# The order of the first loads and the waits ahead of the first norm, in a two-layer kernel on eight cores

## The diff under test

The identity `id16` is loaded ahead of x and counts on `c_ld` first; the sync engine waits for it, issues the other seven constants behind x, and waits for all eight before the fence. VectorE and ScalarE no longer wait for constants, TensorE waits for the identity alone, and GpSimd waits for the second group of x. Each step of the norm waits for its own group of x, as before.

```diff
@@ init_dve
         v.memset(onesf[:], 1.0).then_inc(c_ms, 1)
-        v.wait_ge(c_ld, 16 * 8)
+        v.drain()
 
     def init_sp(sp):
+        sp.dma_start(id16[:], ident16[:, :]).then_inc(c_ld, 16)
         for g in range(4):
             sp.dma_start(bass.AP(x0_all, 4 * g * D, [[NTT * D, 128], [D, 4], [1, D]]),
                          bass.AP(xin.tensor, 512 * g * D, [[D, 128], [128 * D, 4], [1, D]])
                          ).then_inc(x_ld[g], 16)
-        for srct, dst in ((mask_in[0], mask16[0]), (mask_in[1], mask16[1]), (ident16, id16),
-                          (identf, idf), (eye3, eye3_sb),
-                          (tri_le32, trile32), (tri_ge32, trige32), (bqkv, bias_sb)):
+        sp.wait_ge(c_ld, 16)
+        for srct, dst in ((mask_in[0], mask16[0]), (mask_in[1], mask16[1]), (identf, idf),
+                          (eye3, eye3_sb), (tri_le32, trile32), (tri_ge32, trige32),
+                          (bqkv, bias_sb)):
             sp.dma_start(dst[:], srct[:, :]).then_inc(c_ld, 16)
-
-    def init_wait(eng):
-        eng.wait_ge(c_ms, 1)
-        eng.wait_ge(c_ld, 16 * 8)
-
+        sp.wait_ge(c_ld, 16 * 8)
+
+    def init_pe(pe):
+        pe.wait_ge(c_ms, 1)
+        pe.wait_ge(c_ld, 16)
+
+    def init_act(a):
+        a.wait_ge(c_ms, 1)
+
+    def init_pool(g):
+        g.wait_ge(c_ms, 1)
+        g.wait_ge(x_ld[1], 16)
@@ the program of each engine
-            init_wait(pe)
+            init_pe(pe)
             ln_pe(pe, 0)
-            init_wait(a)
+            init_act(a)
             ln_act(a, 0)
-            init_wait(g)
+            init_pool(g)
             attn_first_pool(g)
```

## What the kernel has to compute

```
# x: (8, 2048, 1024); one sequence on each core
xn = layernorm(x)                                   # the stage of the change
x  = x + attention(xn, Wq, bq, Wk, bk, Wv, bv, Wo, bo) + spiking_ffn(xn, W_fc, W_proj)
xn = layernorm(x)
x  = x + mamba_both_directions(xn, ...) + moe(xn, ...)
```

## Where the time went without the edit

| | us |
|---|---|
| time, median of 3 (lowest, highest) | 4041.82 (4041.41, 4046.14) |
| the profiled execution, its own time | 4045.88 |
| its span, slowest core (core 0) | 4044.3 |
| spans of the other cores | 3976.9 to 4024.5 |
| norm's first sums on VectorE, core 0 | 32.21 |
| first work behind the first fence, core 0 | 85.70 |

### Its profile

How to read it: one execution, slowest core, us unless ns; L and a number is a source line. 1 busy time by engine, 2 the same in 40 slices (tenths; PEclk the granted TensorE clock), 3 DMA queues, 4 the chain that set the end, 5 groups by cost and what they waited for, 6 DMA issues and landing times.

```text
span 4044.3 us, 66700 instructions; the slowest of 8 cores (3976.9 to 4044.3 us)
## 1 busy us (share of the span) xinstructions
PE 3307.3 (82%) x23020; PEld 1740.9 (43%) x23020; DVE 1396.5 (35%) x2152; ACT 1552.9 (38%) x3377; POOL 441.9 (11%) x577
## 2 busy tenths in 40 slices
PE   3988888999998249996777699747689899999499
PEld 1444444444443225553334355423334555555244
DVE  4311111134545722224555122247722222222122
ACT  3487888621120513334656333347721122222000
POOL 1450000010010331001000000000000000000011
PEclk9998999999999569997989899878889999999799
DMA  6489999134453154647776356565453677775763
GB/s 155 128 100 113 113 113 109 21 58 79 68 80 58 68 168 127 147 132 183 178 175 173 73 131 148 142 175 156 132 172 123 229 258 258 255 253 188 255 204 140
DMA packets 337375, 590.06 MB, mean 146 GB/s; under 512 B 87072, under 2 KB 232096, under 8 KB 320416
## 3 DMA queue, kind: packets, MB, share of 16 engines
q0 software_dynamic: 62512, 284.87, 36.4%
q1 hardware_dynamic: 274544, 300.92, 23.3%
HBM read 554.66 MB, written 223.61 MB: 192 GB/s over the span
## 4 chain that ended last, share of the span: by engine, by line
PE 67%; DMA 11%; ACT 7%; issue 5%; DVE 5%; SPq 2%; POOL 1%; POOLq 1%; another core or an unknown queue 1%; DVEq 1%; ACTq 0%
PE pb L1871 12%; PE pb L1105 6%; PE pb L1885 6%; PE pb L2020 6%; PE pb L897 5%; PE pb L1093 5%; PE pb L885 5%; DMA ydram<-yT 4%; PE pb L680 3%; PE pb L1128 3%; PE pb L695 2%; PE pb L655 2%; ACT L L1455 2%; PE pb L1613 2%; PE pb L737 1%
## 5 line engine op out<-in xcount | busy, mean ns | idle before, releaser
L804 ACT ACTIVATE Ebuf<-pb 128x512 bf16<-128x512 f32 x1024 | 512.5, 694 | 173.8 <-PE pb L680 172.3
L1898 ACT ACTIVATE moe_s<-pb 128x384 bf16<-128x384 f32 (+1 forms) x176 | 89.7, 509 | 614.2 <-PE pb L1871 548.7
L1455 ACT ACTIVATE L<-pb,lbias 128x128 bf16<-128x128 f32 x1024 | 278.8, 390 | 48.4 <-PE pb L1372 47.5
L2020 PE MATMUL pb<-wp,yT_all 128*128 128x512 bf16 x1024 | 223.4, 382 | 54.6 <-DMA yT_all<-ydram 54.6
L1093 PE MATMUL pb<-wzb,xn 128*128 128x512 bf16 x1024 | 250.9, 390 | 19.6 <-DMA wzb<-wz 19.2
L1105 PE MATMUL pb<-xn,wxb 128*128 128x512 bf16 x1152 | 256.5, 381 | 6.3 <-ACT raw L1203 6.3
L680 PE MATMUL pb<-q,k 64*128 64x512 bf16 x1024 | 243.9, 395 | 15.2 <-ACT Ebuf L804 9.0
L1885 PE MATMUL pb<-w2s,ge 128*128 128x512 bf16 x1120 | 245.2, 379 | 4.1 <-DVE ge L1919 4.0
L1919 DVE TENSOR_TENSOR ge<-moe_s,pb 128x384 bf16<-128x384 bf16 (+1 forms) x176 | 101.7, 578 | 388.7 <-PE pb L1871 388.7
L655 PE MATMUL pb<-xn,wqb 128*128 128x512 bf16 x512 | 197.3, 406 | 45.2 <-DMA wqb<-wqk 41.1
L695 PEld LDWEIGHTS pb<-vall,Ebuf 128*128 128x128 bf16 x4096 | 197.2, 100 | 79.0 <-issue 31.6
(11 more groups left out here) (255 smaller groups left out, 4820.3 us busy)
## 6 DMA issues: line engine op xcount, KB each, us to landing
w_bf<-w POOLq DMA_DIRECT2D x48, 1024.0 KB, 116.4
yexp<-yrow SPq DMA_DIRECT2D x54, 512.0 KB
wfcb<-wfc POOLq DMA_DIRECT2D x64, 256.0 KB, 3.9
wpjb<-wproj POOLq DMA_DIRECT2D x16, 1024.0 KB, 8.3
zs<-zst SPq DMA_DIRECT2D x128, 128.0 KB
xs<-xs_stage SPq DMA_DIRECT2D x64, 256.0 KB, 3.4
xw<-xw_stage SPq DMA_DIRECT2D x64, 256.0 KB, 4.1
xd<-xD_stage SPq DMA_DIRECT2D x64, 256.0 KB, 4.4
```

The lines of the kernel that those rows point to most:

```text
L804: a.activation(Ebuf[h][s % 4][:], SC[h][s % 2][:], AF.Exp, bias=-12.0, scale=0.125).then_inc(a_exp, 1)
L1455: m = a.activation(Lb[n % 2][:, (i * 4 + h) * 128:(i * 4 + h + 1) * 128], B1[u % 2][:, h * 128:(h + 1) * 128], AF.Exp, bias=lbias[d][:, kk ...
L2020: i = pe.matmul(pb[n % 4][:], yT_all[tb % 2][:, at:at + 128], wpb[m // 16][:, m % 16 * D + dh * 512:m % 16 * D + (dh + 1) * 512], start=(m ...
```

## Timing with the edit

The edit hardly moved the run time (-0.43%).

The changed kernel takes 4023.61 us (median of 15 runs) where the kernel before takes 4041.82. The ratio is 0.9957, 95% interval 0.9942 to 0.9973, which is 11 to 23 us of gain. The profiled execution took 4018.8 us. All ratios here leave out runs in which one die ran at a lower clock, so they are not always the quotient of the medians.

A forecast was written before the change was run, and what follows sets the result against it. The prediction took the kernel, where the change acts, to be bound by a wait for the last constant at 32.0 us, not by an engine: 19 us earlier start less 1 us for collision, 4042 - 18 = 4024 us, range 4013 to 4033 us.

The forecast's parts named there:

- The wait that was taken away: Start of the norm: it begins at 13 us on the first group of x instead of 32 us, 19 us earlier.
- The identity: Constants before the norm: only the identity is needed there; with it ahead, the first x group is given 13 us, not about 12.
- The collision of weights and x: DMA engines during the norm: GpSimd's weight loads, sent near 18 us, compete with the last two x groups; 1 us taken off.
- even sharing: DMA engines split evenly between weights and x: third group near 30 us, last near 43 us, all weights by 52 us.
- The 1 us taken off for it: Allowance for weights and x colliding on the DMA engines, lowering the gain from 19 to 18 us.
- The way to slower: Weights take most of the DMA engines, last two x groups land near 52 us or later, stage loses 10 us: 4052 us.
- What is carried on: Stages behind the first fence: all of them move with it, so the whole kernel gains the 18 us.

## Afterwards

### Why the prediction was right

The main cause: the norm had waited to 32 us for eight constants that queued behind 8 MB of x, while its first group of x was there at 12 us; the change lets it start then, and every later stage moves with it. The prediction said 4024 us, in a range of 4013 to 4033; the kernel takes 4023.61.

- **The wait that was taken away.** Predicted: the norm starts at 13 us, 19 us earlier. Measured over the eight cores: first sums at 12.1 us where they were at 31.8, 19.7 us earlier. With the new order of the loads but the old waits, sums start at 32.3 us and the work behind the fence at 85.8, as before (85.3): the waits had to go. In the kernel before, VectorE's first sums stood 30.2 us for the last constant; in the changed one they stand 10.2 us for the first group of x.
- **The identity.** Predicted in half a sentence, that nothing in the norm needs the constants but the identity, with 1 us for loading it ahead of x and no price for leaving it behind. Ahead it costs at most some 0.7 us (first sums at 12.1 us, 11.4 with it behind x). Behind it costs far more: with all the new waits but the identity behind x, it lands at 41.0 us, the first transpose moves from 24.8 to 40.8 us, and 16.0 of the 19.6 us are lost. Wait and place are worth little apart and 20 us together.
- **The collision of weights and x.** Predicted: even sharing, so the last group of x near 43 us, wanted near 45, and the weights in by 52 us. Measured: the last x at 39.5 us, wanted at 44.3; the last weights at 24.1 + 28.5 = 52.6 us. The 1 us taken off for it was not needed: the norm took 53.3 us where it took 53.2 before. With the weights sent at once, x came too late: first sums at 16.2 us, first transpose at 34.3, 9.6 us lost at the fence. With the weights held back until all constants were in, nothing was lost (fence at 65.5 us). So GpSimd's wait for the second group could be longer for free, but not be left out. The even sharing itself held nearly: with the weights sent at once, three groups of x landed at 16.4, 42.1 and 51.8 us where an even split gave 18, 43 and 50, and from 3 to 42 us the queue of x had 56.6% and that of the weights 46.3% of the time of the DMA engines, with 1628 and 1333 packets (the profile's shares sum to a little over 100%). The Trainium skill, page "DMA: Bandwidth & Descriptors", section "Queues, rings and completion order", says that each DMA engine goes round robin, packet by packet, between the queues that have work. The nearly even packets and shares of the two queues agree with that rule.
- **The way to slower.** Predicted: the weights take most of the DMA engines, the last two groups of x land near 52 us, the norm stalls past its old end of 85.4 us, and 10 us are lost, for 4052 us. That price does not come out of its own numbers: a third group 20 us late (52 us, wanted at 32) puts the fence near 66 + 20 = 86 us, where it was before. And no run went that way: even with the weights sent at once the norm ended near 75 us.
- **What is carried on.** Predicted: all that follows the fence moves with it. 19.6 us at the fence are 19.7 at the feed-forward stage and 18.5 us in the median span of the cores. That the medians of the time differ by 18.2 us, as forecast to 0.2 us, is luck: the interval is 11 to 23 us, the start came 0.7 us earlier than forecast, the 1 us taken off was not lost at the fence, and about 1 us went in the later stages instead.

One number ties the runs together. From the first transpose to the work behind the fence it is 40.9 or 41.0 us in all six kernels (85.3 - 44.4 before, 65.7 - 24.8 changed; 85.8 - 44.8, 81.7 - 40.8, 65.5 - 24.6 and 75.3 - 34.3 in the four experiments). Whatever moved the first transpose moved the stage, one for one; nothing else moved these medians by more than 0.1 us.

The time of the slowest core scatters too much to confirm this to a few microseconds: the order of the loads alone and the identity behind x gained nothing and 3.6 us at the fence and still came out at ratios of 0.997 and 0.9975 to the kernel before, with intervals (0.9939 to 1.0002 and 0.9956 to 0.9995) that hold these gains only near their upper end. The mean span of the eight cores scatters less and ranks the kernels as the fence does. Against 4010.1 us before, it is lower by 2.1 us with the new order and the old waits, 6.3 with the identity behind x, 16.4 with the weights sent at once, 23.0 in the changed kernel and 23.3 with the weights held back. At the fence these gained -0.5, 3.6, 10.0, 19.6 and 19.8 us.

Open: all five gain some 3 to 6 us more in the mean span than at the fence. The kernel before, from whose mean all five are taken, ranges from 3999.8 to 4025.0 us, so its mean may simply be a few us high; no run shows whether it is.

### What to carry to other kernels

A semaphore that counts a whole batch of loads makes every engine wait for the slowest of them: split it by who needs what first, and put a small operand that is needed early ahead of the large ones in its queue; it takes both. Before freeing another engine to load earlier, count what it shares with the stream the stage still lives on, and let it wait if its data is not wanted yet. When the gain is half a per cent and the time scatters by nearly as much, read it from the starts of the stages on all cores, and from the mean span of the cores rather than from the slowest one.

### What the runs showed of the hardware that I had not expected

A 32 KB load takes 2.2 us to land at the head of the sync queue (core 4 of the changed kernel) and 33.0 us right behind the four loads of x, with the weights beside them (core 2 of the run with the identity behind x). Small constants issued behind x wait as long: in the changed kernel the bias, 12 KB, takes 30.8 us to land (the DMA issues of core 4: names, engine, count, KB each, us to landing).

```profile
id<-ident SPq DMA_DIRECT2D x1, 32.0 KB, 2.2
...
bias_sb<-bqkv SPq DMA_DIRECT2D x1, 12.0 KB, 30.8
```

The cores leave the first fence within 2.0 us of each other (84.5 to 86.5 us before) and end 67 us apart (3976.9 to 4044.3 us), and the slowest is not the same core from run to run. The scatter that hides a gain of 10 us is made in the later stages, not at the start.
